# Spreading the preparation of the attention stages: first batch first, and layer 1's share inside the feed-forward stage before it

## The edit

In layer 0 the preparation is reordered: keys, the values of batches 0 and 1, the masked high keys of batch 0, then the rows, weights and queries of the first group, the values of batches 2 and 3, and the first maxima. TensorE, ScalarE and GpSimd wait for four loads of constants where they waited for six. The masked forms of the other batches are made inside the halves, in both layers: the high keys by ScalarE in halves 0 to 2 (16 operations of 77 columns in half 0, eight of 154 columns in each of the next two), the low keys by GpSimd (one operation a batch and key group), the values by TensorE and VectorE in halves 0, 3 and 5. A value group is masked by one VectorE operation in place of two; the columns of ones are written once a layer. The preparation of the ternary weights is shifted by some slots.

In layer 1 the keys are made in the third batch of the feed-forward stage; the first group's statistics, norm, transposes and weights in its last batch; the queries, the masked high keys of batch 0, three of the eight maxima and the values of batch 0 among the last tiles' leftovers; the other maxima and values follow the last addition. The tile of the output bias, the prepared keys and values and the selection matrix move to other places in SBUF.

```diff
+        SELECT_AT, SELB = (0, 0, 3, 5), (2, 6)
+        KEYB, VALB = ((2, 3), (1, 1)), ((1, 2, 3, 1), (1, 0, 1, 0))
+        OTHER = 6, 2
...
+            def select_values(l, b):
+
+                pe.wait_ge(sem("sel_in"), 16 * (l + 1))
+                pe.wait_ge(sem("vlo_ready"), B * l + (B if b or l else 3))
+                after(pe, "v_ready", KC * (B * l + b))
+                if l and b == 0:
+                    pe.wait_ge(sem("hqT_ready"), NT + 1)
+                i = SELECT_AT[b]
+                if i > 1:
+                    pe.wait_ge(sem("att_out"), 2 * (NG * l + i - 1))
+                for g in range(KC):
+                    for c in range(NC5):
+                        col = g * P + HD * HEAD0[c]
+                        last = T.matmul(ps[:, SELB[l or b > 0] + g, c * 96:(c + 1) * 96].rearrange("p (a n) -> p a n", a=2),
+                                        sels[l][0:NK, c * P:(c + 1) * P], vss[l][0:NK, b, :, col:col + 48],
+                                        start=True, stop=True)
+                    last.then_inc(sem("vsel_ps"), 1)
...
+            def extras(l, i, behind):
+
+                for b in range(1, B):
+                    if SELECT_AT[b] == i:
+                        behind.setdefault(1, []).append(lambda b=b: select_values(l, b))
+                if l == 0 and i == 2:
+                    behind.setdefault(1, []).append(weight_sums)
+
...
             def attention(l):
-                prep(l)
-                pe.wait_ge(sem("c_in"), 96)
+                xh, xl, q0, q1, mxs, mt = query_jobs(l, 0, 0, 0, first=True)
+                if l == 0:
+                    keys(0, 0)
+                    keys(0, 1)
+                    context_values(0, 0)
+                    context_values(0, 1)
+                    pe.wait_ge(sem("c_in"), 64)
+                    xh()
+                    xl()
+                    pe.wait_ge(sem("wsplit"), 1)
+                    q0()
+                    q1()
+                    context_values(0, 2)
+                    context_values(0, 3)
+                    select_values(0, 0)
+                    pe.wait_ge(sem("kb0_ready"), 1)
+                    for job in (*mxs, mt):
+                        job()
+                else:
+                    context_values(1, 1)
+                    mxs[4]()
+                    context_values(1, 2)
+                    mxs[5]()
+                    context_values(1, 3)
+                    mxs[6]()
+                    mxs[7]()
+                    mt()
+                    select_values(1, 0)
+                    pe.wait_ge(sem("ffn_out"), NT)
                 pe.wait_ge(sem("vlo_ready"), B * (l + 1))
-                xh, xl, q0, q1, mxs, mt = query_jobs(l, 0, 0, 0, first=True)
-                xh()
-                xl()
                 pe.wait_ge(sem("wsplit"), 2 * (l + 1))
-                q0()
-                q1()
-                select_values(l)
-                pe.wait_ge(sem("kb0_ready"), l + 1)
-                for job in (*mxs, mt):
-                    job()
-                pe.wait_ge(sem("kb_ready"), 3 * (l + 1))
-                pe.wait_ge(sem("v_ready"), KC * B * (l + 1))
+                pe.wait_ge(sem("ind_in"), 32)
                 scores(l, 0, 0, 0, 0)
                 scores(l, 0, 0, 0, 1)
                 for b in range(B):
@@ -664,6 +731,8 @@
...
             def ffn():
+
+                def first_rows(a):
+
+                    pe.wait_ge(sem(("xhi_ready", "xlo_ready")[a]), NG + 1)
+                    if a:
+                        pe.wait_ge(sem("xThi_ready"), NG + 1)
+                    else:
+                        pe.wait_ge(sem("xqT_ready"), 2 * B)
+                    transposes(1, xs[a]).then_inc(sem("xT_ps"), 1)
...
+                        if b == B - 2 and t in (2, 4):
+                            keys(1, t // 4)
+                        if last and t in (3, 5):
+                            first_rows(t == 5)
...
-                for n in range(LAGS["project"]):
-                    behind(NT + n, TB + n)
+                q0, q1, mxs = query_jobs(1, 0, 0, 0, first=True)[2:5]
+                pe.wait_ge(sem("gl_ready"), NT)
+                pe.wait_ge(sem("wsplit"), 3)
+                q0()
+                q1()
+                behind(NT, TB)
+                behind(NT + 1, TB + 1)
+                hidden_t(NT - 1, TB - 1)
+                pe.wait_ge(sem("kb0_ready"), 2)
+                mxs[0]()
+                mxs[1]()
+                project(NT - 2, TB - 2)
+                context_values(1, 0)
+                mxs[2]()
+                project(NT - 1, TB - 1)
+                mxs[3]()
...
+            def more_keys(l, i, n):
+
+                if i == 0 and n == 0:
+                    act.wait_ge(sem("kb0_ready"), l + 1)
+                if i > 2 or n >= HG:
+                    return
+                b0, b1 = (1, 2) if i == 0 else (2, B)
+                for g in range(KC) if i == 0 else (i - 1,):
+                    last = A.mul(KB[:, b0:b1, 0, g, n * NK:(n + 1) * NK],
+                                 KTs[l][:, 0, g, b0 * NK:b1 * NK].rearrange("p (b k) -> p b k", k=NK), maskk[:, n:n + 1])
+                if n == HG - 1 and i != 1:
+                    last.then_inc(sem("kbhi_ready"), b1 - b0)
 
             def half(l, i, par, front, back):
                 gi = i + NG * l
@@ -886,6 +988,7 @@
                 at = SLOTS["act"]
                 for n in range(NSLOT):
                     exp(n)
+                    more_keys(l, i, n)
...
+                if l == 0:
+                    exp_table()
+                    keys_hi(0, 0)
+                    keys_hi(0, 1)
+                    values_hi(0, 0)
+                    values_hi(0, 1)
+                    act.wait_ge(sem("c_in"), 64)
+                    A.activation(gsc[:, 2:4], gsr[:, 2:4], ACT.Tanh).then_inc(sem("tanh"), 1)
+                    A.activation(gsc[:, 4:6], gsr[:, 0:2], ACT.Tanh).then_inc(sem("tanh"), 1)
+                    weights_hi()
+                    x_hi(0)
+                    act.wait_ge(sem("bq_ready"), 1)
+                    q_hi(0, 0, 0)
+                    q_hi(0, 0, 1)
+                    values_hi(0, 2)
+                    values_hi(0, 3)
+                else:
+                    for b in range(1, B):
+                        values_hi(1, b)
...
+            def first_keys(l):
+                for g in range(KC):
+                    last = V_.tensor_tensor(KB[:, 0, 0, g, :].rearrange("p (h k) -> p h k", k=NK),
+                                            KTs[l][:, 0, g, 0:NK].unsqueeze(1).to_broadcast([P, HG, NK]),
+                                            maskk.unsqueeze(2).to_broadcast([P, HG, NK]), ALU.mult)
+                last.then_inc(sem("kb0_ready"), 1)
+
+            def ones():
+                dst = V.rearrange("p b n (j v) -> p (b n j) v", v=VW)[:, :, HD].rearrange("p (a n) -> p a n", a=B * KC)
+                V_.tensor_copy(dst, maskone.unsqueeze(1).to_broadcast([P, B * KC, 6 * NC5]))
+
+            def masked_values(l, b):
+                for g in range(KC):
+                    dve.wait_ge(sem("vsel_ps"), KC * (B * l + b) + g + 1)
+                    dst = V[:, b, g * NC5:(g + 1) * NC5, :].rearrange("p c (j v) -> p (c j) v", v=VW)
+                    V_.tensor_tensor(dst[:, :, 0:HD], ps[:, SELB[l or b > 0] + g, 0:NC5 * 96].rearrange("p (j v) -> p j v", v=HD),
+                                     maskv.unsqueeze(2).to_broadcast([P, 6 * NC5, HD]), ALU.mult).then_inc(sem("v_ready"), 1)
...
                 half(l, 2 * b + 1, 1, not last, not last, True, extra)
 
             def attention(l):
-                V_.memset(one1, 1.0).then_inc(sem("one_set"), 1)
                 if l == 0:
+                    query_bias(0)
                     dve.wait_ge(sem("x_in"), 16)
-                norm_stats(NG * l, 0)
-                norm(NG * l, 0)
-                prep(l)
-                V_.memset(mx, 0.0).then_inc(sem("mx_zero"), 1)
-                dve.wait_ge(sem("mx_zero"), l + 1)
-                for n in range(KC * GT):
-                    maxima(NG * l, n, other=True)
+                    norm_stats(0, 0)
+                    keys_lo(0, 0)
+                    keys_lo(0, 1)
+                    norm(0, 0)
+                    values_lo(0, 0)
+                    values_lo(0, 1)
+                    dve.wait_ge(sem("c_in"), 64)
+                    first_keys(0)
+                    ones()
+                    weights_lo(0, 0)
+                    x_lo(0)
+                    weights_lo(0, 1)
+                    q_lo(0, 0, 0)
+                    q_lo(0, 0, 1)
+                    values_lo(0, 2)
+                    values_lo(0, 3)
+                    zero_maxima(0)
+                    for n in range(KC * GT):
+                        maxima(0, n, other=OTHER[0])
+                    dve.wait_ge(sem("tanh"), 2)
+                    link(V_.tensor_scalar(gsc[:, 0:2], gsc[:, 4:6], 1.0 / WS, None, ALU.mult))
+                    output_bias(0)
```

(141 more changed lines are left out.)

185 lines of the change are left out of this document (102 added, 83 removed).

## The computation

```python
x = x + tanh(g_xattn[0]) * L0_attention(layernorm(x), ctx, ctx)   # 16 heads of 16, keys and values from ctx
x = x + tanh(g_ffn[0])   * L0_bitlinear_ffn(layernorm(x))         # 256 -> 1024 -> 256, ternary weights
x = x + tanh(g_xattn[1]) * L1_attention(layernorm(x), ctx, ctx)   # the same shape, with biases
x = x + tanh(g_ffn[1])   * L1_mixture(layernorm(x))               # 8 experts, the top 2 of each row
# attention: Q = x Wq, K = ctx Wk, V = ctx Wv; softmax(Q K^T / 4) V; then Wo and bo
```

## The kernel as it stood

| what | value |
|---|---|
| time, median of 3 runs | 1227.89 us (1226.43 to 1229.75) |
| profiled execution: time, span | 1228.98 us, 1226.6 us |
| mean granted TensorE clock | 0.925 of full speed |
| busy share of the span: PE, DVE, POOL, ACT | 85%, 73%, 55%, 48% |
| chain that ended last: PE, DVE, POOL, issue, ACT | 53%, 26%, 9%, 6%, 4% |
| the stages on that chain: last addition of the feed-forward stage | ends at 452.79 us |
| last of the first eight score maxima: layer 0, layer 1 | ends at 48.34 us, 487.30 us |
| granted clock: 460 to 470, 470 to 480, 480 to 490 us | 0.66, 0.82, 0.50 |
| VectorE busy in 440 to 450 us, ScalarE busy there | 6.05 of 10 us, 8.97 of 10 us |
| 80 to 180 us, busy: PE, DVE, POOL, ACT | 88.19, 79.61, 73.38, 62.82 us |

### Its profile

One profiled execution on the slowest core, in us unless ns is written; L12 is line 12 of the kernel. 1 busy time (PEld: TensorE's weight loads), 2 busy tenths in 40 slices (PEclk: granted clock), 3 DMA queues, 4 the chain that ended last, 5 costly groups with the idle time before them and its releaser, 6 DMA issues.

```text
span 1226.6 us, 28513 instructions
## 1 busy us (share of the span) xinstructions
PE 1038.5 (85%) x9427; PEld 745.9 (61%) x9428; DVE 891.4 (73%) x1998; ACT 587.4 (48%) x1091; POOL 675.0 (55%) x614
## 2 busy tenths in 40 slices
PE   6678888768888885788888764699999999999997
PEld 2345555444444452355555454588888888888886
DVE  3877888786999968677887677466666666666664
ACT  1456665546878873566666462123332233223321
POOL 4257777766677754567777600244444445444544
PEclk7799999999999896899999865699999999999999
DMA  9011111104111110021111276222232223223231
GB/s 304 10 36 36 36 36 35 57 36 134 42 52 52 53 35 1 20 68 53 53 53 52 70 237 214 71 38 43 46 44 44 48 46 47 43 44 52 43 43 18
DMA packets 55964, 74.98 MB, mean 61 GB/s; under 512 B 11154, under 2 KB 44308, under 8 KB 55764
## 3 DMA queue, kind: packets, MB, share of 16 engines
q1 hardware_dynamic: 40724, 54.52, 13.8%
q0 software_dynamic: 15168, 19.50, 10.0%
HBM read 48.69 MB, written 27.13 MB: 62 GB/s over the span
## 4 chain that ended last, share of the span: by engine, by line
PE 53%; DVE 26%; POOL 9%; issue 6%; ACT 4%; DMA 2%; SPq 1%; POOLq 0%; DVEq 0%; ACTq 0%
PE ps L805 17%; PE ps L819 16%; DVE WE L1156 5%; POOL WE L1661 2%; PE ps L510 2%; DVE area L1230 2%; DVE WE L1398 2%; PE ps L578 2%; DVE WE L1139 2%; PE ps L793 1%; POOL area L1692 1%; PE ps L561 1%; PE ps L563 1%; PE ps L562 1%; PE ps L564 1%
## 5 line engine op out<-in xcount | busy, mean ns | idle before, releaser
L1046 ACT ACTIVATE X<-ps,b1t 128x256 f32<-128x256 f32 x312 | 130.7, 470 | 329.2 <-PE ps L805 329.2
L1814 POOL DMA_INDIRECT out<-area x78 | 124.7, 1599 | 207.0 <-issue 188.0
L805 PE MATMUL ps<-area,WE 128*128 128x256 f16 x1872 | 215.7, 275 | 5.6 <-DVE area L1545 3.4
L819 PE MATMUL ps<-WE,X 128*128 x1872 | 210.6, 273 | 0.0
L805 PEld LDWEIGHTS ps<-area,WE 128*128 x1872 | 183.2, 99 | 34.9 <-issue 11.0
L819 PEld LDWEIGHTS ps<-WE,X 128*128 128x128 f16 x1872 | 181.6, 98 | 20.3
L1692 POOL TENSOR_TENSOR area<-WE,area 128x512 f16<-128x512 f32 (+1 forms) x112 | 134.4, 1202 | 92.9 <-ACT WE L885 91.3
L882 ACT ACTIVATE area<-ps 128x512 f16<-128x512 f32 (+1 forms) x160 | 96.0, 600 | 108.0 <-PE ps L564 107.4
L1806 POOL DMA_INDIRECT area<-rows,area x82 | 83.6, 1019 | 89.1 <-DVE area L1534 55.0
L1156 DVE TENSOR_REDUCE WE<-ps 128x8 bf16<-128x616 f32 x128 | 101.3, 797 | 37.2 <-PE ps L510 36.5
L578 PEld LDWEIGHTS ps<-WE,area 128*128 128x128 f16 (+1 forms) x1920 | 67.9, 97 | 73.0 <-DVE area L1230 26.2
(11 more groups left out here) (227 smaller groups left out, 1994.5 us busy)
## 6 DMA issues: line engine op xcount, KB each, us to landing
area<-ew SPq DMA_DIRECT2D x24, 512.0 KB, 3.8
WE<-late SPq DMA_DIRECT2D x16, 512.0 KB, 7.1
WE<-ew SPq DMA_DIRECT2D x8, 512.0 KB, 5.3
late<-WE SPq DMA_DIRECT2D x8, 512.0 KB, 3.0
late<-area SPq DMA_DIRECT2D x8, 512.0 KB, 2.9
out<-X SPq DMA_DIRECT2D x8, 512.0 KB, 4.6
rows<-area SPq DMA_DIRECT2D x8, 512.0 KB, 4.0
X<-x SPq DMA_DIRECT2D x3, 1024.0 KB, 11.4
```

What stands on the lines that cost most here:

```text
L805: last = T.matmul(ps[:, H1 + q, (m % 2) * ST:(m % 2 + 1) * ST], lw, xsT[:, par, w, c, :], start=n == 0, stop=n == 5)
L819: last = T.matmul(ps[:, YB2[s_], 0:D], hid[:, par, w, m * ST + s_ * P:m * ST + (s_ + 1) * P], rw, start=n == 0, stop=n == 3 * MC - 1)
L1046: last = A.activation(gel[:, q, v * ST:(v + 1) * ST], ps[:, 1 + q, v * ST:(v + 1) * ST], ACT.Gelu, bias=b1t[:, bass.ds(e * MC + 2 * q + v, ...
L1814: G.indirect_dma_start(out, bass.IndirectOffsetOnAxis(ap=scatter_now[:, par, s_:s_ + 1], axis=0), yb[:, par, s_, :], None, bounds_check=B ...
```

## Expected

Where the change acts, it took a serial stretch, mostly VectorE's work, in which no half can start, as the bound. Terms: 1228 - 21 - 10 + 12, about 1209 us; predicted 1208 us, range 1196 to 1222.

## Measured

Change in run time: +1.0%.

The kernel after takes 1239.03 us, the median of six runs (1234.52 to 1243.77); the kernel before, beside it, 1228.14 us (1225.85 to 1229.75). The ratio is 1.0100, with a 95% interval of 1.0071 to 1.0130: about 11 us slower, where 1208 us was forecast. The profiled execution took 1238.08 us, its span is 1236.2 us, 9.6 us more than that of before.

The account below looks back on a forecast made before the run.

Parts of the forecast that it names:

- 34.5 us of serial preparation in layer 1 shrink by about 21: Layer 1's start, last feed-forward addition to last first maximum: 34.5 - 5 - 6 - 2, about 21 us saved.
- Of some 23 us inserted a layer I charge 6, so 12 in all.: Both layers' halves: inserted GpSimd, ScalarE and value-mask operations delay blocks, buffers hide part; 12 us given back.
- 2 us for keys and rows inside the feed-forward stage.: Feed-forward stage before layer 1: making keys and rows there costs 2 us of the saving.
- I charge 6 of these 8.6 us: Leftovers before the last addition: masked keys 3.3, maxima 2.3, queries and values 3 us; VectorE not full, 6 charged.
- Layer 0: I count 10 us.: Layer 0's start: no wait for late constants, two masked keys and value masks off the path; 10 us saved.
- The way to slower.: Halves: every inserted operation delays its half in full, 46 us against 31 saved, ending at 1243 us; slower 0.06.

## Looking back

### Why the prediction was wrong

The prediction was a sum: 34.5 us of serial preparation in layer 1 shrink by about 21, layer 0's start gives 10, and the halves, which take in the masks, give back 12. That would have been 1209 us; measured were 1239.03 us against 1228.14 before, so the sign was wrong too.

**The cause.** The main cause of the loss is the masking of the values of batches 2 and 3 in the fourth and sixth half (halves 3 and 5) of each layer. With these masks and their selection products left out the kernel took 1222.51 us, 16.5 us less, and was faster than the kernel before (ratio 0.9953, 0.9929 to 0.9976); moved to half 0 they cost less too, and the kernel took 1230.17 us. The work itself is small, four times 1.2 us of VectorE and 0.7 us of TensorE. Its price in layer 1 was 4.2 us in half 3 and 5.0 us in half 5, of two kinds. VectorE waits 2.4 us for the selection products with its next work behind it, so that the next group's queries, maxima and low parts come 1.9 us late. And that delay moves VectorE's first subtraction of low parts into GpSimd's addition of the output bias: 0.68 us became 2.65 us. With only that addition moved two slots later, and the masks in place, the subtraction took 0.97 us and the kernel 1232.15 us, so by the medians the collision is some 7 of the 16.5 us; the halves of the one execution that was profiled show 3.3.

**"Of some 23 us inserted a layer I charge 6, so 12 in all."** This is what the operations moved into the halves were to cost, and it is the step that failed most: the halves gave back 30.7 us, 19.3 in layer 0 and 11.4 in layer 1. The two halves of each layer with the late value masks grew by 20.9 us, all others together by 9.8. The kinds of work were thrown together and weighed by their duration, and the weighing was the wrong way round. The masked keys, 12.4 us of ScalarE and 7.3 us of GpSimd in layer 1 and the same operations in layer 0, cost next to nothing beside the value masks: with all of them left out the kernel took 1237.69 us, 1.3 us less, within the scatter. ScalarE was busy for 62.82 of 100 us in the halves before and had room for them; that this is the reason is argued, not tried. The value masks are an eighth of that work, but stand in VectorE's program in front of a step that the next maxima wait for, and need an answer from TensorE first.

**"2 us for keys and rows inside the feed-forward stage."** This failed as well. Up to its last batch the stage grew by 8.8 us, counted from the end of layer 0's halves. TensorE's second key product waits for VectorE to have read the first from the same bank, and TensorE is some ten microseconds ahead of VectorE there: it stood for 10.46 us. This wait was not foreseen. With VectorE's read one tile earlier the wait was 2.43 us and layer 1's first exponential came 6.6 us earlier. The kernel took 1236.18 us, 2.9 us less by the medians, which is within the scatter; made beside the move of the masks to half 0, the same edit took 1230.17 us to 1222.70.

**"I charge 6 of these 8.6 us" for the leftovers.** These are the masked keys, maxima, queries and values put among the last tiles' work of the feed-forward stage. The charge was mis-sized, but little: the stretch from the last gelu to the last addition grew by 8.3 us. Behind that addition the time to layer 1's first exponential fell by 26.9 us, from 37.9 to 11.0. The step that was forecast there, 34.5 us to about 5, was nearly right. Against it stand 8.8 us up to the stage's last batch, 0.6 in that batch and 8.3 behind it, 17.7 in all where 8 were charged, so layer 1's start gained 9.2 us and not 21. With VectorE's read of the keys one tile earlier the same three were 1.4, 5.7 and 3.9 us, 11.0 in all, so the wait is most of the excess.

**"Layer 0: I count 10 us."** Right in mechanism and somewhat low: the first exponential came 13.7 us earlier.

**The way to slower.** The prediction named the sign's other side as every inserted operation delaying its half in full, 1243 us. The measured time lies near that figure, but the mechanism is another: the long ones of those operations delayed almost nothing in sum, and a few short ones delayed their half by more than their length. That the figure comes close is luck.

Two edits that leave all the work in, the masks in half 0 and the read of the keys one tile earlier, took 1222.70 us together, 16 us less than the kernel after and 5 us less than before (ratio 0.9963, 0.9948 to 0.9977). That they turn the sign supports the account; it does not complete it. Layer 0's halves stayed 14 us longer than before in that kernel. Its half 2, 31.9 to 32.3 us against 28.5 in every kernel with the change, has the ternary weights' means and first rounding in it now; the prediction had no term for moving them. The pattern looks like that of the value masks: in the kernel after VectorE waits 2.4 us there for TensorE's sums in front of the next group's queries, and the subtraction that took 0.68 us there takes 2.4 to 2.5 us in all seven kernels with the change, where it starts 0.4 to 0.5 us behind the start of GpSimd's bias addition. That half was not tried by itself. And half 1 of layer 0 took either 26.8 to 26.9 us or 28.2 to 30.8 us, each kernel being profiled in one execution; what decides it stays open.

### What to carry to other kernels

Price an inserted operation by what stands behind it in its engine's program and by what it waits for, and not by its length: here 39 us of masks on ScalarE and GpSimd cost about 1 us, within the scatter, and 5 us of masks on VectorE, in front of a step that the next maxima waited for, cost 16.5. When an engine is made later by two microseconds, look in the timeline at what the other engines do two microseconds later. And before an engine is made to wait on another's operation of the same step, look whether both are at that step at the same time: here TensorE was ten microseconds ahead, and its lead was the price of the wait.

### What the runs showed of the hardware

A VectorE subtraction of two SBUF tiles that starts 0.25 us behind the start of a GpSimd addition of 2.34 us takes 2.65 us in place of 0.68, and ends 0.56 us behind it. It looks like a wait rather than a slower run: beside a GpSimd operation of 1.22 us (the masked keys in half 0 of layer 1) that started 0.25 us before it, the same subtraction took 1.52 us and ended 0.55 us behind it. The 2.65 us were met in three kernels: the kernel after, the one with the earlier read of the keys and the one without the masked keys in the halves. Where the subtraction was over 1.0 us before the addition started, as before the change, both ran at their own length. A GpSimd operation does not always hold it: beside one on 128x4 elements, of 1.04 us, it kept its 0.68 us.
